# Recurrence of a two-layer vision kernel: extra 512-column products on TensorE, ahead of the first step and in every step of the first half

### What does this kernel compute?

```python
def _gru_dir(x, wih, whh, bih, bhh, reverse):
    gx = jnp.einsum('blc,gc->blg', x, wih) + bih
    def step(hprev, gxt):
        gh = hprev @ whh.T + bhh
        r = jax.nn.sigmoid(gxt[:, :h] + gh[:, :h])
        z = jax.nn.sigmoid(gxt[:, h:2 * h] + gh[:, h:2 * h])
        n = jnp.tanh(gxt[:, 2 * h:] + r * gh[:, 2 * h:])
        hn = (1.0 - z) * n + z * hprev
        return (hn, hn)
...
y = jax.nn.silu(fwd + bwd) * jax.nn.silu(z)
y = jnp.einsum('bld,cd->blc', y, w_out).reshape(B, H, W, C)
return x + y
```

### What was edited?

Ahead of the first step TensorE runs 24 products of 512 columns, and after the state and input products of each step of the first half (m is None) three or four more, by the step's place among eight. Their operands are weights that lie in SBUF already, their result goes into ps_g, and nothing reads it.

```diff
@@ -47,6 +47,8 @@
 INPUTS = (1, 2, 2, 2, 3, 2, 0, 0)
+STREAMS = (4, 4, 4, 3, 3, 3, 4, 4)
+WARM_UP = 24
 SPLITS = (3, 5, 6, 7)
@@ -1309,6 +1311,12 @@
+            def keep_streaming(n):
+
+                for _ in range(n):
+                    pe.matmul(ps_g[:, :], wx_hi[:, 0, :], wx_lo[:, 0:BANK // P, :].rearrange("d w e -> d (w e)"),
+                              start=True, stop=True)
+
             def iteration(i, m, last):
                 for f in range(2):
                     ahead = [(g, k) for g in range(G3) for k in range(DK)] if not (last and f == 1) else []
@@ -1323,6 +1331,8 @@
                                 input_part(c, 1 - f, g, k)
                         if m is not None:
                             gate_step(m, f, j)
+                        else:
+                            keep_streaming(STREAMS[j])
@@ -1335,6 +1345,7 @@
                 for g in range(G3):
                     for k in range(DK):
                         input_part(c, 0, g, k)
+            keep_streaming(WARM_UP)
             walk(pe, iteration, drain)
```

### Where does the old version spend its time?

The page is one execution under the profiler, slowest core; times in us unless marked ns, Lnnn a source line. Parts: engine busy times, 40 slices in busy tenths (PEclk is TensorE's granted clock), DMA queues, the critical chain, the costliest instruction groups (busy, mean ns, idle before and its releaser), DMA issues.

```text
span 8203.2 us, 284477 instructions
## 1 busy us (share of the span) xinstructions
PE 6680.2 (81%) x106306; PEld 5406.8 (66%) x106306; DVE 6000.3 (73%) x22162; ACT 5042.4 (61%) x17252; POOL 1933.4 (24%) x1709
## 2 busy tenths in 40 slices
PE   8888888888888857777777777778989989989988
PEld 5666655666665546666666666667777777777777
DVE  6777777777777746666666666667888888888887
ACT  6777777777777735555555555555565655655655
POOL 5666666666666600000000000000000000000000
PEclk9999999999999955555555555555555555555555
DMA  0111111211111110000000000001111111111111
GB/s 23 18 22 18 18 18 18 31 18 22 18 18 18 18 27 17 16 15 17 16 15 17 16 15 17 16 15 41 57 52 55 56 52 55 56 52 55 55 52 56
DMA packets 481061, 245.16 MB, mean 30 GB/s; under 512 B 317407, under 2 KB 451423, under 8 KB 479169
## 3 DMA queue, kind: packets, MB, share of 16 engines
q1 hardware_dynamic: 480804, 242.66, 12.9%
HBM read 143.48 MB, written 99.09 MB: 30 GB/s over the span
## 4 chain that ended last, share of the span: by engine, by line
PE 42%; ACT 10%; DVE 9%; issue 2%; DMA 0%; ACTq 0%; DVEq 0%
PE ps_rz L1262 10%; PE ps_rz L1266 7%; PE ps_rz L1264 6%; DVE new L1181 5%; DVE h_hi L1183 5%; ACT z L1118 4%; ACT cand L1123 4%; PE ps_g L1285 3%; PE ps_ns L1262 3%; PE ps_ns L1264 3%; PE ps_ns L1266 3%; PE ps_g L1304 2%; ACT zc L1120 2%; PE ps_rz L1250 1%; PE ps_rz L1251 1%
## 5 line engine op out<-in xcount | busy, mean ns | idle before, releaser
L1262 PE MATMUL ps_rz<-h_hi,wh_hi 97*128 97x16 f16 x18432 | 1584.7, 176 | 997.1 <-DVE h_hi L1183 938.8
L1262 PEld LDWEIGHTS ps_rz<-h_hi,wh_hi 97*128 97x128 f16 x18432 | 1214.3, 104 | 1572.6 <-DVE h_hi L1183 1557.2
L1264 PE MATMUL ps_rz<-h_hi,wh_lo 97*128 97x16 f16 x18432 | 1539.1, 174 | 0.0
L1105 ACT ACTIVATE hist<-state 96x64 f32<-96x64 f32 x2304 | 737.2, 320 | 1061.9 <-DVE state L1185 1061.9
L1170 DVE TENSOR_TENSOR t<-ps_ns,r 96x64 f32<-96x64 f32 x2304 | 508.2, 221 | 1021.4 <-ACT r L1115 1021.4
L1264 PEld LDWEIGHTS ps_rz<-h_hi,wh_lo 97*128 97x128 f16 x18432 | 1241.0, 105 | 0.0
L1266 PE MATMUL ps_rz<-h_lo,wh_hi 96*128 96x16 f16 x18432 | 1216.4, 176 | 0.0
L1262 PE MATMUL ps_ns<-h_hi,wh_hi 97*128 97x16 f16 x9216 | 1047.6, 174 | 0.0
L1264 PE MATMUL ps_ns<-h_hi,wh_lo 97*128 97x16 f16 x9216 | 1047.5, 174 | 0.0
L415 POOL TENSOR_TENSOR p_lo<-kept_full,p_hi 128x512 fp32r<-128x512 f32 x640 | 826.5, 1303 | 396.8 <-ACT p_hi L489 265.5
L1115 ACT ACTIVATE r<-ps_rz 96x64 f32<-96x64 f32 x2304 | 507.4, 220 | 610.4 <-PE ps_rz L1266 610.4
(11 more groups left out here) (167 smaller groups left out, 19467.2 us busy)
## 6 DMA issues: line engine op xcount, KB each, us to landing
state_scratch<-hist SPq DMA_DIRECT2D x288, 192.0 KB, 2.1
xw<-xhat_scratch SPq DMA_DIRECT2D x288, 96.0 KB, 1.9
h_fw<-state_scratch SPq DMA_DIRECT2D x144, 192.0 KB, 2.8
h_rv<-state_scratch SPq DMA_DIRECT2D x144, 192.0 KB, 2.7
xT<-in_xT SPq DMA_DIRECT2D x16, 864.0 KB, 15.5
x_raw<-in_x SPq DMA_DIRECT2D x16, 864.0 KB, 5.5
x_scratch<-norm SPq DMA_DIRECT2D x16, 864.0 KB, 4.8
xhat_scratch<-xhT SPq DMA_DIRECT2D x16, 864.0 KB, 14.8
```

Source lines behind the costliest of these rows:

```text
L1105: act.activation(hist[c][:, f, :, :, j], state[c][:, :].rearrange("d (k b) -> d k b", k=DK), ACT.Copy).then_inc(sem(f"hist_done{c}"), 1)
L1262: pe.matmul(out, wh_hi[:, w, :], h_hi[c][:, cols], start=(g == 2 and k == 0), stop=False, skip_group_check=True)
L1264: pe.matmul(out, wh_lo[:, w, :], h_hi[c][:, cols], start=False, stop=False, skip_group_check=True)
```

### How long did it take before?

| | |
|---|---|
| time, median of 2 runs | 8213.69 us (8209.19 to 8218.2) |
| the profiled execution: its own time, its span | 8205.16 us, 8203.2 us |
| busy, share of the span | PE 81%, PEld 66%, DVE 73%, ACT 61%, POOL 24% |
| TensorE's granted clock, mean | 0.658 of 2.4 GHz |
| clock, attention stage (500 to 2500 us) | 0.94 to 0.96 |
| clock, recurrence, first half (3000 to 5600 us) | 0.50, PE 72% busy |
| clock, recurrence, second half (5600 to 8000 us) | 0.50, PE 88 to 90% busy |
| chain of waits | PE 42%, ACT 10%, DVE 9% of the span |

### What was expected?

The prediction took the recurrence's serial chain, not TensorE, as the bound. A gain of 25 to 70 us, less about 8 us for the 24 products, net about 40 us, gave 8170 us, range 8070 to 8300.

### Did it help?

The kernel now needs 10.4% more time.

The changed kernel took 9069.83 us (median of 2 runs, 9067.72 to 9071.94) against 8213.69 us: a ratio of 1.1042, with a 95% interval of 1.1015 to 1.1068. The profiled execution took 9071.94 us, its span is 9070.0 us.

A forecast was written before the change was run, and what follows sets the result against it.

The forecast's parts named there:

- that the steps would hold the clock for most of the first half: First half of the recurrence: extra products nearly fill TensorE's idle time and hold the raised clock for most of 1168 steps.
- one stretch of the attention stage with 1.84 us of 4.00 busy at the full clock: Attention stage, kernel before: TensorE busy 1.84 of 4.00 us kept 2.4 GHz, taken as support for holding the clock.
- That the dense start would raise the clock: Ahead of step one: the 24 products, costing about 8 us, were expected to raise TensorE's clock from 1.2 GHz.
- What the clock buys: Products on each step's path at full clock: 0.02 to 0.06 us saved a step, 25 to 70 us in all.
- The forecast's pair of 128-column products: Timing comparison behind the estimated gain: a 128-column product takes 0.244 us at the high clock, 0.285 at the low.
- The clock lost for part of the time, the forecast's own way to a slower kernel: First half: a quarter of steps at half clock, each 0.75 us longer, cost 220 us; slower by over 2% had chance 0.17.

### Why was the prediction wrong?

**The main cause.** TensorE's clock fell to 1.2 GHz about 16 us into the recurrence and stayed there, and at that clock the three or four extra products of a step run past the moment at which h_hi is ready. In the traces TensorE runs its products in the order of the program, so the serial chain of a step (products with h_hi, r, candidate, new state, h_hi again) waits behind them: 1.10 us in one of the longest steps, 0.72 us in the mean step, 840.9 us over the 1168 steps of the first half, of 856 us measured on the total. With 37 extra products in eight steps in place of the change's 29 the clock held at 2.4 GHz and the kernel took 8220.12 us, 850 us less than with fewer products. With only 10 in eight steps, at half clock, the recurrence took 5205.2 us from its first r to its last, exactly that of the kernel before: what ended before h_hi was free, what ran past it was paid.

**The step that failed: that the steps would hold the clock for most of the first half.** They held it for seven steps of 1168. The forecast rested on one stretch of the attention stage with 1.84 us of 4.00 busy at the full clock. One stretch that held does not tell that a pattern of work holds, and the trace of the kernel before has a counterexample 24 us ahead of it:

```profile
1040.00:1044.00 4.00, 1.89 (x6) 0.82 (x6) 3.97 (x13) 3.24 (x6) 4.00 (x4) 1.00 0.01 2
1044.00:1048.00 4.00, 1.64 (x10) 1.03 (x10) 3.97 (x4) 0.89 (x2) 4.00 (x5) 1.00 0.00 0
1048.00:1052.00 4.00, 4.00 (x12) 2.96 (x11) 2.00 (x6) 3.90 (x8) 2.72 (x3) 0.57 0.00 0
1052.00:1056.00 4.00, 3.92 (x26) 2.85 (x25) 3.42 (x6) 2.80 (x6) 2.81 (x4) 1.00 0.00 0
```

After two stretches with 1.89 and 1.64 us busy the clock was at half for most of the next one, and full again after it. The recurrence of the kernel before is another: 72% busy in the first half and up to 90% in the second, and half clock in both. The records of short products overlap and say little of the clock either way: the changed kernel was 96% busy from its first step until it lost the clock, and 100% busy for 3.4 ms without getting it back.

**That the dense start would raise the clock: right.** It rose under 2 us into the 24 products, behind 36 input products that ran without a gap. The start was also needed: with the 37 products in eight steps that held the clock, but without the 24 ahead of them, the kernel took 9553.32 us, at half clock through the whole recurrence. What was missed is that a fall is for good in such steps: the attention stage got the clock back, but in no run here did these steps bring a low clock up again. So it could not be lost for a quarter of the steps here and there, as the forecast had it, but only from some step on.

**What the clock buys: little, as forecast, and a little less.** The forecast had 0.02 to 0.06 us a step, net about 40 us. While the clock was full a step took 2.24 us against 2.26 us, and with the clock held through the first half, the recurrence gained 16.6 us, 0.014 us a step; the step with three groups of input products ran past h_hi and took 2.27 us. On the total that kernel took 8220.12 us beside 8222.25 of the kernel before. The forecast's pair of 128-column products (0.244 us at the full clock, 0.285 at half) were two different instructions; the same input product takes 0.22 us with the clock held and 0.29 in the mean at half. The products of 16 columns start about 26 ns apart at either clock (12 intervals in 0.31 us at the full one, 12 in 0.32 us at half) and take 169 ns in place of 174. The Trainium skill, page "TensorE: Matmul & The Clock Gate", section "Wait — 56ns, not 53.3ns?", puts the least distance between the starts of two products at about 25 ns however few columns they have; the trace agrees.

**The clock lost for part of the time, the forecast's own way to a slower kernel: the mechanism was the right one, its weight too small.** The forecast priced a step at half clock at 0.75 us more and measured is 0.72; one extra product took 0.216 us at the full clock and 0.427 at half, as it had estimated. But it let only a quarter of the steps have it, for 8390 us, and gave it too little chance. That sum also leaves the clock's gain to the quarter that has lost it: by the forecast's own terms it comes to about 8405 us. At the price it named, all 1168 steps come to 8213.69 + 876 = 9090 us, and 9069.83 was measured.

**What stays open.** Which steps are too empty to hold the clock is not settled. With the two steps without input products filled up to six, the clock came through them and fell in the third step of the next group of eight (9315.58 us). In the two kernels that held it, with 37 and with 53 extra products in eight steps, the trace has no pause of TensorE in the whole first half; in those that lost it there were pauses, in the changed kernel four between the first step and the fall, of 0.26 us at most. Whether these pauses or the fewer columns made the difference is not shown, and that 37 hold the clock was seen in one execution.

### What carries over to other kernels?

Work that is put into idle time to keep TensorE's clock up has to be priced at both clocks: if it fits only at the full one, the kernel has two speeds, and one fall can cost far more than the clock could ever give (840.9 us against 16.6 here). Before that, ask what the clock buys on the path: where short products are bound by their starts, as here (2.24 against 2.26 us a step), holding it is worth almost nothing. And read the granted clock by stretches, not from the busy share.

### What did the runs show of the hardware?

- Raising and keeping the clock are different things: the same steps (37 extra products in eight) ran at 2.4 GHz through the first half of the recurrence behind 24 dense products, and at 1.2 GHz through it without them, TensorE 100% busy in both.
- The clock fell in the changed kernel with no long pause of TensorE ahead of it: the longest since the first step was 0.26 us. The Trainium skill, page "TensorE: Matmul & The Clock Gate", section "HAM oscillation — how this bites in real kernels", ties the fall to long idle gaps of TensorE. Here it fell without one, and the measurement decides.
- Ten extra products in eight steps lost the clock 5 us after the first r, 29 after 16 us, 33 after 23 us; 37 kept it for the 2.6 ms until they ended.
